# Two three-tap chunks of a convolution worked together, x chunk by x chunk, in the filling of an eight-core kernel

**Trace summary.** How to read it: one execution, slowest core, us unless ns; L and a number is a source line. 1 busy time by engine, 2 the same in 40 slices (tenths; PEclk the granted TensorE clock), 3 DMA queues, 4 the chain that set the end, 5 groups by cost and what they waited for, 6 DMA issues and landing times.

```text
span 1511.7 us, 20094 instructions; the slowest of 8 cores (1494.7 to 1511.7 us)
## 1 busy us (share of the span) xinstructions
PE 1467.4 (97%) x7200; PEld 669.7 (44%) x7200; DVE 760.3 (50%) x1289; ACT 277.1 (18%) x735; POOL 142.7 (9%) x255
## 2 busy tenths in 40 slices
PE   6899999999999999999999999899999999999996
PEld 2344444444444444444444445445444444444443
DVE  5776666666666676666153986642111211211144
ACT  2231000000000000000365664312000100110034
POOL 1011111111111111113000000010000000000000
PEclk9999999999999999999999999999999999999998
DMA  8886777777777767777988352872625526427347
GB/s 206 214 218 122 115 114 114 114 116 114 116 114 112 116 112 116 113 116 118 164 149 151 109 171 93 187 161 54 115 40 98 89 49 114 78 48 126 56 154 292
DMA packets 64784, 188.18 MB, mean 124 GB/s; under 512 B 6704, under 2 KB 6832, under 8 KB 64688
## 3 DMA queue, kind: packets, MB, share of 16 engines
q0 software_dynamic: 42416, 130.04, 52.8%
q1 hardware_dynamic: 22272, 56.86, 11.1%
HBM read 300.12 MB, written 16.78 MB: 210 GB/s over the span
## 4 chain that ended last, share of the span: by engine, by line
PE 88%; DMA 6%; DVE 3%; issue 1%; ACT 1%; ACTq 0%; SPq 0%; DVEq 0%; POOLq 0%
PE psB L313 20%; PE psA L313 19%; PE psB L478 15%; PE psA L478 14%; PE psA L437 4%; PE psB L284 4%; PE psA L406 4%; DMA xs<-xT 3%; PE psA L417 2%; PE psA L427 2%; DMA bias_b<-projb 1%; DMA bias_a<-projb 1%; DMA wraw<-cw 1%; PE psB L458 1%; PE psB L488 1%
## 5 line engine op out<-in xcount | busy, mean ns | idle before, releaser
L478 PE MATMUL psA<-wfs,x1ta 128*128 128x512 bf16 x1024 | 228.2, 379 | 0.0
L478 PE MATMUL psB<-wfs,x1tb 128*128 128x512 bf16 x1024 | 226.2, 379 | 0.0
L677 DVE TENSOR_TENSOR w<-wraw 128x512 f32<-128x512 bf16 x176 | 121.5, 690 | 193.5 <-DMA wraw<-cw 191.4
L313 PE MATMUL psA<-xt,wraw 128*128 128x512 bf16 x704 | 213.4, 380 | 1.6 <-DVE wab L681 1.6
L313 PE MATMUL psB<-xt,wraw 128*128 128x512 bf16 x704 | 211.2, 379 | 0.0
L313 PE MATMUL psA<-xt,wab 128*128 128x512 bf16 x704 | 210.1, 380 | 0.0
L313 PE MATMUL psB<-xt,wab 128*128 128x512 bf16 x704 | 209.4, 379 | 0.0
L892 POOL DMA_DIRECT2D wraw<-cw x192 | 101.6, 530 | 607.3 <-PE psA L313 260.8
L478 PEld LDWEIGHTS psB<-wfs,x1tb 128*128 128x128 bf16 x1024 | 100.2, 98 | 120.8
L478 PEld LDWEIGHTS psA<-wfs,x1ta 128*128 128x128 bf16 x1024 | 99.6, 98 | 117.3
L680 DVE TENSOR_TENSOR wab<-w,wraw 128x512 bf16<-128x512 f32 x176 | 121.8, 692 | 19.4 <-DVE w L677 1.4
(11 more groups left out here) (105 smaller groups left out, 1088.2 us busy)
## 6 DMA issues: line engine op xcount, KB each, us to landing
wraw<-cw POOLq DMA_DIRECT2D x192, 384.0 KB, 4.6
wfs<-Wp POOLq DMA_DIRECT2D x32, 1024.0 KB, 8.8
xs<-xT SPq DMA_DIRECT2D x32, 513.0 KB, 17.4
xst<-xn SPq DMA_DIRECT2D x16, 1024.0 KB, 5.7
out<-stg SPq DMA_DIRECT2D x32, 512.0 KB, 4.8
pjw<-projw POOLq DMA_DIRECT2D x8, 1024.0 KB, 49.2
wqb<-wq POOLq DMA_DIRECT2D x4, 512.0 KB, 13.6
wkb<-wk POOLq DMA_DIRECT2D x2, 1024.0 KB, 27.1
```

Of the source, the lines that this page charges most:

```text
L313: mm = e.matmul(pbank((oc % 2) * 4 + comp), w, xt_ap(dc, comp), start=(dc == 0), stop=(dc == DC - 1))
L478: mm = e.matmul(pbank(half * 4 + t), x1t_tile(half, dc, t), wfs[n % NWS][:, i * 512:(i + 1) * 512], start=(dc == 0), stop=False)
L677: e.tensor_add(w02[:, :], raw[:, 0:n], raw[:, 2 * n:3 * n]).then_inc(sem["w02_v"], 1)
```

**Old kernel.**

| | before |
|---|---|
| median of 3 runs | 1510.79 us (1510.3 to 1511.89) |
| the profiled execution | 1513.24 us, span 1511.7 us on its slowest core |
| spans of the eight cores | 1494.7 to 1511.7 us |
| TensorE matmuls busy | 1467.4 us, 97% of the span |
| VectorE / ScalarE / GpSimd busy | 50% / 18% / 9% |
| plain matmuls (L284) | 384, the last begins at 136.9 us |
| their waits named by the trace | weights 14.0 us (once, at the start), x 4.4 us (three times) |

**Reference program.**

```python
def attn(inputs):                       # per core: 1024 tokens x 4096
    x = conv1d(inputs, conv_w, padding='SAME') + conv_b   # 3 taps, 4096 -> 3072
    q, k, v = split(x, 3)               # each 1024 wide
    qh, kh, vh = q @ wq + bq, k @ wk + bk, v @ wv + bv    # 16 heads of 64
    p = softmax(causal(qh / 8 @ kh.T))  # in blocks of 128 tokens
    return ((p @ vh) @ wo + bo) @ proj_w + proj_b         # 1024 -> 4096
x = layernorm(x + attn(x))
x = layernorm(x + (x @ W.T + b + sum_e probs[e] * (x @ A[e].T) @ B[e].T))
```

**Patch.** The plain pieces of output chunks 1 and 2 of one group become one loop over the four x chunks: for each x chunk first the six matmuls of chunk 1, then the six of chunk 2. Each piece is still counted in `piece_t` by its own last matmul; those are now matmuls 42 and 48 of the pair. The wait for the second piece's weights stands ahead of matmul 7. The loads, the rings, the other engines and the number of matmuls are as they were.

```diff
     def tensor_prog(e):
-        def plain_piece(p, oc, g):
-            raw, b0 = wraw[p % NSLOT], 4 + 2 * (oc - 1)
-            e.wait_ge(wraw_ld[p % NSLOT], 16 * (p // NSLOT + 1))
+        def plain_pair(p, g):
             for c in range(NP):
                 dc = g * NP + c
-                if oc == PLAIN[0]:
-                    e.wait_ge(sem["xp_a"], dc + 1)
-                for tap in range(3):
-                    for h in range(2):
-                        mm = e.matmul(
-                            pbank(b0 + h),
-                            raw[:, (tap * NP + c) * 128:
-                                (tap * NP + c + 1) * 128],
-                            xp[dc % NXP][:, h * TH + tap:h * TH + tap + TH],
-                            start=(dc == 0 and tap == 0),
-                            stop=(dc == DC - 1 and tap == 2))
-            mm.then_inc(sem["piece_t"], 1)
+                for oc in PLAIN:
+                    s = (p + oc - 1) % NSLOT
+                    if c == 0:
+                        e.wait_ge(wraw_ld[s], 16 * ((p + oc - 1) // NSLOT + 1))
+                    if oc == PLAIN[0]:
+                        e.wait_ge(sem["xp_a"], dc + 1)
+                    for tap in range(3):
+                        for h in range(2):
+                            mm = e.matmul(
+                                pbank(4 + 2 * (oc - 1) + h),
+                                wraw[s][:, (tap * NP + c) * 128:
+                                        (tap * NP + c + 1) * 128],
+                                xp[dc % NXP][:, h * TH + tap:
+                                             h * TH + tap + TH],
+                                start=(dc == 0 and tap == 0),
+                                stop=(dc == DC - 1 and tap == 2))
+                    if c == NP - 1:
+                        mm.then_inc(sem["piece_t"], 1)
...
         for p, (oc, g) in enumerate(PIECES):
-            if oc in PLAIN:
-                plain_piece(p, oc, g)
-            else:
+            if oc == PLAIN[0]:
+                plain_pair(p, g)
+            elif oc not in PLAIN:
                 min_piece(p, oc, g)
```

**After the run.** Change in run time: +0.8%.

The change makes the kernel slower by 0.8%: the ratio to the kernel before is 1.008, with a 95% interval of 1.0063 to 1.0096.

What follows compares the result with a forecast made beforehand. The prediction saw the filling bound by nearly always busy TensorE and 85 to 95% busy DMA engines feeding each other through rings. Weights waits 14 + restarts 6 - savings 8 = 12 us later: 1522 us, range 1510 to 1537.

Steps and rivals of the forecast that it cites:

- late release of a weight slot: In the filling, loads of a group's second piece issue later; weights waits of 14 us in six of seven later groups.
- what follows the filling: Behind the filling TensorE works without gaps, so all 12 us of delay reach the end.
- The size, 12 us and 1522 us: Filling ends 12 us later, from 14 + 6 - 8; forecast time 1522 us, chance of slower 0.78.
- the low end: Weights waits in the filling taken as 14 us of 13 to 26 us, because a stalled TensorE thins x traffic.
- The terms for the clock: In the filling: 6 us added for slow restarts; 1.7 us and some 2 us taken off for restart and clock sag.
- slow restarts: TensorE in the filling restarts slowly behind each new weights wait, perhaps 1 us each, 6 us in all.
- the slow restart behind the longest wait for x: In the filling, 30 matmuls took 8.3 us instead of 6.7; the change removes this, 1.7 us.
- a clock that sags in dense stretches: Clock sagging to 0.91 in the densest groups of the filling goes away, some 2 us gained.
- The other side: If weight loads in the filling land in 6.5 us, no weights wait is left: about 1505 us; chance of faster 0.10.
- The waits for x: TensorE's three waits for x in the filling, 4.4 us in all, go as each chunk feeds 12 matmuls, not 6.

**Why the prediction was right.**

**The main cause, late release of a weight slot, was right.** Weights go through a ring of four slots, and the load of the second piece of a group waits for the slot of the first piece of the group before. In the changed order that first piece ends at matmul 42 of 48 instead of 24, so the load is released 18 matmuls later, and the piece is wanted 18 matmuls earlier. TensorE waited 14.9 us per core for weights in the filling, in the mean, where it had not waited for them before. Of these, 13.3 us are waits for loads that are released late. The other 1.6 us stand in the first group, whose loads wait for no slot: there only the earlier need counts, a term that the prediction left out. Waits for x and for transformed weights, 3.4 us per core in the mean before, shrank to 0.1 us. The difference, 11.6 us, is about the 11.3 us by which the filling ended later, and what follows the filling took as long as before, as the prediction had it. Two runs speak for the release and against the order. With the order left as it was and that load held back until 24 matmuls lay between release and need, which also held the two loads behind it, the kernel became 1.75% slower with 22.0 us of such waits. With the changed order and a fifth slot, and one load of a later stage kept in its old place, 3.1 us of the waits were left, 1.7 us of them in the first group, and the time was 0.9988 of the kernel before (0.9976 to 1.0).

**The size, 12 us and 1522 us, was right, in part by luck.** The prediction put the waits for weights at 14 us, the low end of 13 to 26 us: six waits of 2.2 us, from a load that lands after 8.3 us against 6.4 us for the 28 matmuls between release and need, with 0.3 us of signalling. Its 6.4 us is a slip, since 28 of 48 matmuls in 11.4 us are 6.65 us. On the slowest core of the changed kernel the time from issue to need was 5.3 us, less than the 6.1 us meant, but the seven loads landed after 7.5 us in the mean (4.3 to 11.3 us), less than 8.3 us. The two errors offset each other. The waits were far from equal: 5.1 to 6.6 us in the second group of every core, 4.2 us or less in the later ones. The reason given for the low end, that a TensorE that stalls thins the x traffic, is not shown: the same loads did land after 9.7 us in the mean before, but no run parts this reason from others.

**The terms for the clock were mis-sized, and nearly offset each other.** The prediction added 6 us for slow restarts, 1 us behind each wait, and took off 1.7 us for the slow restart behind the longest wait for x and 2 us for a clock that sags in dense stretches: 2 us more in all. The windows of the changed kernel's slowest core, by group (us, length, busy and count of TensorE, of its weight loads and of the other engines; then granted clock, DMA share, GB/s), show them at other sizes:

```profile
34.32:55.73 21.41, 15.45 (x65) 6.50 (x64) 10.77 (x15) 6.24 (x6) 1.59 (x3) 0.84 0.66 182
55.73:71.91 16.18, 14.02 (x65) 6.14 (x64) 8.67 (x13) 4.13 (x4) 1.59 (x3) 1.00 0.80 178
71.91:88.03 16.12, 14.18 (x66) 6.09 (x65) 9.73 (x14) 4.25 (x4) 1.59 (x3) 1.00 0.98 219
88.03:102.10 14.07, 14.01 (x66) 6.14 (x64) 13.97 (x20) 3.18 (x3) 1.59 (x3) 1.00 0.82 223
102.10:122.84 20.74, 16.57 (x66) 6.82 (x64) 13.49 (x19) 6.13 (x6) 1.59 (x3) 0.84 0.75 191
```

Of these groups only the ones with waits of 5.96 and 4.17 us ran below the full clock, at 0.84 in the mean; their TensorE was busy 15.45 and 16.57 us. The groups with waits of 1.2 to 2.2 us, and the one without a wait, ran at the full clock, 14.0 to 14.2 us busy. In the kernel before, a group without any wait ran at 0.91 on the slowest core (first line) and took 15.2 us; on core 6, which waited for nothing in its whole filling, the same stretch ran at 1.00 (second line) and a group took 13.9 us:

```profile
97.20:112.40 15.20, 15.20 (x66) 6.53 (x65) 12.98 (x18) 4.39 (x5) 1.59 (x3) 0.91 0.85 227
...
97.20:112.40 15.20, 15.14 (x71) 6.84 (x71) 13.26 (x19) 5.30 (x5) 1.59 (x3) 1.00 0.91 226
```

So on the slowest core about 4 us went to slow stretches in two groups, 1.4 and 2.6 us over 14.0, and about 1 us came back in most of the others; its filling outside the waits was 2 us shorter than on the slowest core before. Over the eight cores it hardly changed, 117.9 us before and 117.6 us after, where the prediction had it rise by 2 us. Whether the short waits hold the clock up is open, since core 6 kept it without any.

**The other side did not come.** The prediction named one way to a faster kernel: if the loads landed in 6.5 us, no wait would be left. That bound was too high: the time from issue to need was 5.3 us, and a load that landed after 6.5 us left a wait of 1.17 us. One of seven loads on the slowest core landed below it. The waits for x did go, as it said. With the fifth slot in both kernels, the changed order waited 2.1 us for x where the old one waited 8.6 us, its filling ended 4.0 us earlier, and the kernel was 5 us faster.

**A page on the price of a load.** The Trainium skill, in "DMA: Bandwidth & Descriptors", section "Anatomy of one DMA — SWDGE (gpsimd) path", gives about 2.0 us and the bytes over 436 GB/s for one load issued by GpSimd; for these 384 KB (393,216 bytes as they land) that is an estimate of 2.9 us, less than the 5.3 us from issue to need, and by the same fit it is 3.8 us for the bytes read, twice as many, since the weights lie in memory as f32 and land as bf16. By either no wait would be left. The trace differs: such a load took 4.3 us at the end of the filling and 6.4 to 11.3 us while x was loaded beside it.

**What to carry to other kernels.**

In a ring of buffers, count the work between the last use of a slot and the first use of what is loaded into it, and set it against the landing time of a load under the traffic of that stage. An order that uses two buffers in turn moves the release of the first one late and the need of the second one early at once; share the operand if you like, but give the ring a slot for it. Here that brought back the time of before (0.9988, with an interval up to 1.0), not a clear gain. An extra slot is not free either: the load it lets go earlier can take DMA time from a stream that is needed sooner, and a shift of a microsecond can change which of two queues goes first in a stage far behind.

**What the runs showed that was not expected.**

- The same fifth slot made the kernel before slower by 0.63%: 5.8 to 9.5 us of waiting for x on every core at 40 to 44 us, and 9 us in the projection in the mean of the cores.
- In the projection, a 1 MB load of x landed after 7.9 us when it was issued 0.8 us ahead of a 2 MB load on another queue, and after 18.3 us when it was issued 1.1 us behind it; VectorE, which needs it and a small load right behind it, waited 4.53 and 10.43 us. The Trainium skill, "DMA: Bandwidth & Descriptors", section "Queues, rings and completion order", says that each DMA engine takes turns between its queues packet by packet; the landing times show that the later load is slowed, not how the turns are taken.
- What made GpSimd issue that 2 MB load early is open. In the kernel before it came 2.5 us behind the end of the projection tile that releases it, in the run with the fifth slot 0.55 us, at the same pace of TensorE and VectorE. The runs only show that putting the two loads back in their old order took the projection back from 155 to 159 us to 146 to 152 us.
- The granted clock in the filling differs between cores that do the same work: in one stretch without any wait it was 0.91 on one core of the kernel before and 1.00 on another, and a group took 15.2 and 13.9 us. What decides it is open.
